# A node network whose first layer is padded to the whole TensorE array

### What does this kernel compute?

```python
def mlp(h, W1, b1, W2, b2):
    return relu(h @ W1 + b1) @ W2 + b2

flow_processed = mlp(flow_total_in, Wf1, bf1, Wf2, bf2)        # 64 hidden, 64 out
flow_total = segment_sum(flow_processed, dest, num_segments=12500)
y = mlp(flow_total, Wn1, bn1, Wn2, bn2)                        # 64 hidden, 32 out
out = layernorm(x + y)
```

### What does the change do?

`wh` becomes 128 by 128: zeros, with the joined 65 by 64 weights in the upper left; column 64 stays zero, and columns 65 to 127 repeat the first 63 columns. The bias becomes a column of 128, with a 1 at row 64 (the ReLU turns zero plus one into the row of ones that the second layer's bias needs, so the fills of the hidden tiles go) and zeros below. `wn2` becomes 128 by 32, zero below row 64, so the repeated hidden rows add nothing. The first layer now reads all 128 rows of the tile of F, whose lower 63 rows `pq_rows` sets to zero; the ReLU works on 128 rows, and the hidden tiles have 128 rows. The flow and the backward sums still use F's 65 rows.

```diff
...
         mu, nis, wt, clear, loads = weight_tiles(sb, w)
-        wh = sb("wh", [H + 1, H])
+        wh, bias_h, wn2_h = sb("wh", [P, P]), sb("bias_h", [P, 1]), sb("wn2_h", [P, C])
         edge_order(nc, nis, clear, loads, weights_in, src, dst, ea3, ea16, edges, Z, Y, consts, thr, thr_h, flags, x, X, bwd_dram)
...
         block_tables(nc, "blocks", below[1], first[1], col, ones, tab_i[1], tab_f[1], off_s, blk_s, less_first_s, loops,
-                     wt, wh, ident)
+                     wt, wh, bias_h, wn2_h, ident)
         node_products(nc, "pq", [(X, C, C, None)], False, [wt["wpq"]], 2 * H, Z, 2 * H, ident)
-        pq_rows(nc, "pqrows", Z, qp_dram, F)
+        pq_rows(nc, "pqrows", Z, qp_dram, YHF)
         flow(nc, go, "flow", s_src, s_dst, s_ea16, qp_dram, bwd_dram, Z, F, wt, ident, col, col2, ones, ones_b,
...
         backward_sums(nc, go, "bwd", bwd_dram, F, col, off_s, blk_s, less_first_s, loops)
-        node_mlp(nc, "mlp", F, X, wt, wh, Z, out)
+        node_mlp(nc, "mlp", YHF, X, wh, bias_h, wn2_h, Z, out)
 
...
 
-def block_tables(nc, tag, below, first, col, ones, tab_i, tab_f, row_off, row_blk, to_row, loops, wt, wh, ident):
+def block_tables(nc, tag, below, first, col, ones, tab_i, tab_f, row_off, row_blk, to_row, loops, wt, wh, bias_h, wn2_h, ident):
 
...
             sem(n) for n in ("iotas", "halved", "totals", "vec", "tables", "stored", "reread"))
-        wf2_turned, wf2_out, joined, wh_out = (sem(n) for n in ("wf2_turned", "wf2_out", "joined", "wh_out"))
+        wf2_turned, wf2_out, joined, wh_out, blank = (sem(n) for n in ("wf2_turned", "wf2_out", "joined", "wh_out", "blank"))
         block = own.enter_context(nc.Block())
...
             nc.vector.tensor_scalar(below[:, 0:NB1], below[:, 0:NB1], float(EP), 0.5, ALU.add, ALU.mult).then_inc(halved, 1)
+            nc.vector.memset(wh[:, :], 0.0).then_inc(blank, 1)
+            nc.vector.memset(wn2_h[:, :], 0.0).then_inc(blank, 1)
+            link(nc.vector.memset(bias_h[:, :], 0.0))
+            nc.vector.memset(bias_h[H:H + 1, :], 1.0).then_inc(blank, 1)
             link(nc.vector.memset(zero[:, :], 0.0))
...
         def _(act):
+            act.wait_ge(blank, 3)
+            nc.scalar.activation(bias_h[0:H, :], wt["bn1"][:, :], ACT.Copy).then_inc(wh_out, 1)
+            nc.scalar.activation(wn2_h[0:H + 1, :], wt["wn2"][:, 0:C], ACT.Copy).then_inc(wh_out, 1)
             act.wait_ge(wf2_turned, 1)
...
             act.wait_ge(joined, 1)
-            nc.scalar.activation(wh[:, :], joined_p[0:H + 1, 0:H], ACT.Copy).then_inc(wh_out, 1)
-            act.wait_ge(wh_out, 1)
+            nc.scalar.activation(wh[0:H + 1, 0:H], joined_p[0:H + 1, 0:H], ACT.Copy).then_inc(wh_out, 1)
+            nc.scalar.activation(wh[0:H + 1, H + 1:P], joined_p[0:H + 1, 0:H - 1], ACT.Copy).then_inc(wh_out, 1)
+            act.wait_ge(wh_out, 4)
 
...
 
-def node_mlp(nc, tag, F, X, wt, wh, tmp, out):
+def node_mlp(nc, tag, F, X, wh, bias_h, wn2_h, tmp, out):
 
...
         sem = Semaphores(nc, own, tag)
-        hid = each("hid", HIDS, [H + 1, G * P])
+        hid = each("hid", HIDS, [P, G * P])
         hid_p, out_p = each("hid_p", HIDS, [P, 512], nc.psum_tensor), each("out_p", OUTS, [P, 512], nc.psum_tensor)
         stat, sd = each("stat", 4, [P, NB]), each("sd", 4, [P, NB])
-        one_set, hid_done, relu_done, out_done, added, vec, var_ready, rooted, normed, written = (sem(n) for n in (
-            "one_set", "hid_done", "relu_done", "out_done", "added", "vec", "var_ready", "rooted", "normed", "written"))
+        hid_done, relu_done, out_done, added, vec, var_ready, rooted, normed, written = (sem(n) for n in (
+            "hid_done", "relu_done", "out_done", "added", "vec", "var_ready", "rooted", "normed", "written"))
         block = own.enter_context(nc.Block())
...
         def _(pe):
-            pe.wait_ge(one_set, HIDS)
             for g in range(len(groups) + 1):
...
                         pe.wait_ge(relu_done, g - HIDS + 1)
-                    nc.tensor.matmul(hid_p[g % HIDS][0:H, 0:n * P], wh[:, :], F[:, b * P:(b + n) * P],
+                    nc.tensor.matmul(hid_p[g % HIDS][:, 0:n * P], wh[:, :], F[:, b * P:(b + n) * P],
                                      start=True, stop=True).then_inc(hid_done, 1)
...
                         last = nc.tensor.matmul(out_p[(g - 1) % OUTS][:, k * C:(k + 1) * C], hid[(g - 1) % HIDS][:, k * P:(k + 1) * P],
-                                                wt["wn2"][:, 0:C], start=True, stop=True)
+                                                wn2_h[:, :], start=True, stop=True)
                     last.then_inc(out_done, 1)
...
                     act.wait_ge(out_done, g - HIDS + 1)
-                nc.scalar.activation(hid[g % HIDS][0:H, 0:n * P], hid_p[g % HIDS][0:H, 0:n * P], ACT.Relu,
-                                     bias=wt["bn1"][:, 0:1]).then_inc(relu_done, 1)
+                nc.scalar.activation(hid[g % HIDS][:, 0:n * P], hid_p[g % HIDS][:, 0:n * P], ACT.Relu,
+                                     bias=bias_h[:, 0:1]).then_inc(relu_done, 1)
                 if quarter < 3 and g == cuts[quarter] + ROOT_LATER:
...
             link = chained(dve, vec)
-            for u in range(HIDS):
-                nc.vector.memset(hid[u][H:H + 1, :], 1.0).then_inc(one_set, 1)
-
             def spread(q):
...
```

### What did one profiled run look like?

How to read it: one execution, slowest core, us unless ns; L and a number is a source line. 1 busy time by engine, 2 the same in 40 slices (tenths; PEclk the granted TensorE clock), 3 DMA queues, 4 the chain that set the end, 5 groups by cost and what they waited for, 6 DMA issues and landing times. The chain is left out here.

```text
span 17511.2 us, 271700 instructions
## 1 busy us (share of the span) xinstructions
PE 10472.6 (60%) x47135; PEld 7878.0 (45%) x47135; DVE 8644.0 (49%) x25215; ACT 3258.8 (19%) x9985; POOL 12147.8 (69%) x12750
## 2 busy tenths in 40 slices
PE   2555555554545455455566666666666666666699
PEld 2444444443444444444344444444444444444498
DVE  4555555556555555555433343333333333333376
ACT  1222222222000000001122222222222222222211
POOL 4777777774777777776377777777777777777700
PEclk7666666666555555555688888888888888888898
DMA  1111111112111111111111111111111111111154
GB/s 44 15 15 15 15 15 15 15 15 71 15 15 15 15 15 15 15 15 12 36 42 42 42 42 42 42 42 42 42 42 42 42 42 42 42 42 42 40 153 120
DMA packets 1841908, 629.29 MB, mean 36 GB/s; under 512 B 1581106, under 2 KB 1684594, under 8 KB 1840952
## 3 DMA queue, kind: packets, MB, share of 16 engines
q0 software_dynamic: 401408, 414.69, 10.6%
q1 hardware_dynamic: 1437374, 214.02, 7.8%
q10 hardware_dynamic: 3098, 0.29, 0.0%
HBM read 512.13 MB, written 149.54 MB: 38 GB/s over the span
## 5 line engine op out<-in xcount | busy, mean ns | idle before, releaser
L931 PE MATMUL conv_agg<-conv_wx,conv_hot 128*128 128x193 f32 (+1 forms) x12544 | 3964.9, 491 | 3989.1 <-DVE conv_wx L871 3989.1
L931 PEld LDWEIGHTS conv_agg<-conv_wx,conv_hot 128*128 128x128 f32 x12544 | 3286.4, 309 | 4667.0 <-DVE conv_wx L871 3533.8
L1275 POOL DMA_INDIRECT backward_rows<-flow_bwd,flow_idx x3136 | 3156.7, 1007 | 959.4 <-issue 955.6
L1286 POOL DMA_INDIRECT flow_qp<-qp_rows,flow_srci x3136 | 3016.0, 962 | 1116.5 <-issue 851.9
L839 POOL DMA_INDIRECT conv_rows<-h_rows,conv_srci x3136 | 2962.9, 945 | 1048.1 <-issue 913.8
L839 POOL DMA_INDIRECT conv_rows<-in_x,conv_srci x3136 | 2966.3, 946 | 1029.3 <-issue 940.2
L1433 PE MATMUL flow_hid_p<-flow_qp,ident 128*128 128x512 f32 x1568 | 1194.2, 853 | 1881.7 <-DMA flow_qp<-qp_rows,flow_srci 1880.3
L863 DVE TENSOR_TENSOR Z<-Z,conv_agg 64x193 f32 (+1 forms) x1568 | 518.7, 331 | 2801.3 <-PE conv_agg L931 2798.9
L871 DVE TENSOR_TENSOR conv_wx<-conv_rows,conv_wgt_p 128x768 f32<-128x768 f32 (+1 forms) x1568 | 1392.1, 888 | 509.0 <-DMA conv_rows<-h_rows,conv_srci 366.3
L1380 ACT ACTIVATE flow_hot_t<-flow_hot_p 128x512 f32<-128x512 f32 x784 | 468.2, 597 | 6139.5 <-PE flow_hot_p L1418 6139.5
L1409 PE MATMUL flow_sum_p<-flow_hot,flow_fwd 128*65 128x128 f32 x6272 | 1037.0, 318 | 826.1 <-ACT flow_fwd L1366 826.1
(11 more groups left out here) (260 smaller groups left out, 13461.6 us busy)
## 6 DMA issues: line engine op xcount, KB each, us to landing
bwd_rows<-backward_rows SPq DMA_DIRECT2D x436, 264.0 KB
conv_rows<-in_x,conv_srci POOLq DMA_INDIRECT x3136
conv_rows<-h_rows,conv_srci POOLq DMA_INDIRECT x3136
flow_qp<-qp_rows,flow_srci POOLq DMA_INDIRECT x3136
backward_rows<-flow_bwd,flow_idx POOLq DMA_INDIRECT x3136
conv_srci<-edges_src SPq DMA_DIRECT2D x1568, 2.0 KB
conv_dsti<-edges_dst SPq DMA_DIRECT2D x1568, 2.0 KB
conv_ea<-edges_ea SPq DMA_DIRECT2D x1568, 6.0 KB
```

The lines of the kernel that those rows point to most:

```text
L931: last = nc.tensor.matmul(agg[u][:, 0:W], hot[u][:, j, :], wx[u][:, j, :], start=(j == 0), stop=(j == T - 1))
L1275: pool.indirect_dma_start(out=bwd_dram[:, :], out_offset=bass.IndirectOffsetOnAxis(ap=idx[u][:, j:j + 1].bitcast(U32), axis=0), in_=bwd[u] ...
L1286: pool.indirect_dma_start(out=qp[u][:, j, :], out_offset=None, in_=qp_dram[:, :], in_offset=bass.IndirectOffsetOnAxis(ap=srci[u][:, j:j + ...
```

### How fast was the old version?

| | before |
|---|---|
| time, median of 3 | 17505.9 us (17496.07 to 17506.3) |
| profiled execution, own time | 17513.01 us |
| span of the profile | 17511.2 us |
| mean granted TensorE clock | 0.713 |
| barrier before the node network ends | about 17408.7 us |
| node network: first-layer records, rows*columns of the weights, streamed | 65*64, 65x512, x48, mean 1048 ns |
| node network: second-layer records | 65*128, 65x32, x196, mean 401 ns |
| ReLU on ScalarE, a group | 682 ns |
| variances and scaling on VectorE, after the last product | 7 us |
| backward sums (to 17408): records | 128*65, 128x128, mean 273 ns |
| product "out2" (8250 to 8300): records | 128*128 and 65*128, 128x96 and 65x96, and 128*128, 128*65, 128x128 |
| product "pq" (8400 to 8500): records | 32*128, 32x128, and 128*32, 128x128 |

### Faster or slower?

The kernel needs nearly the same time, 0.17% less.

| | before | changed |
|---|---|---|
| time, median of 20 runs | 17506.32 us | 17479.51 us |
| lowest to highest | 17496.07 to 17517.1 us | 17460.91 to 17492.4 us |
| span of the profile | 17511.2 us | 17480.5 us |
| node network in the profile, first product to end | 101.3 us | 81.8 us |

The ratio is 0.9983, with a 95% interval of 0.9976 to 0.999: 26.8 us, 0.15%, faster. The spread of the changed kernel is 31 us, wider than the 21 us of before, and that is part of the answer. In the two profiles 19.5 us of the gain lie in the network, and 1.2 us in the fills of the hidden tiles, for which the first product no longer waits. The rest of the 26.8 us is within the spread of the runs.

A forecast was written before the change was run, and what follows sets the result against it. The prediction took TensorE at half clock to bound the last stage: 43.1 us saved at full clock, less weight loads and ScalarE's waits, hidden-tile fills offset by new fills and copies, net some 39 us; 17467 us, 8 in 10 between 17456 and 17508.

The forecast's parts named there:

- The prediction's likelier outcome: Whole kernel: faster by over 0.2%, below 17470.9 us, chance 0.57.
- the network is bound by TensorE: Last stage: ScalarE and VectorE wait for TensorE's chain, 3.75 us per group of four blocks at clock 0.50.
- the fill of the array: Both layers' products: weights padded to 128*128 would keep the clock at 2.4 GHz, since being busy does not separate the stretches.
- The saving of a clock held throughout: Node network: 23 of 25 groups, 86.2 us of chain, become 43.1 us; net some 39 us less.
- the fills that went: Start of the last stage: removed fills of the hidden tiles save about 1 us.
- wider first-layer weight load: First layer: gives back up to 0.05 us a group, about 1 us.
- second-layer load that might not halve: Second-layer records, bound by their weight load: gives back 1 to 2 us.
- ScalarE's three waits: Three square roots waiting for VectorE's variances: some 0.7 us each reaches TensorE's chain, about 2 us given back.
- The other outcome that the prediction priced: Last stage: zeros or short streams count for little, clock stays 0.50, only the wider load is left, about 17508 us.

### Why was the prediction right in its time, and wrong in how it came about?

The prediction forecast 17467 us, from 17456 to 17508, since the padded shapes would keep TensorE's clock at 2.4 GHz through the whole node network. The changed kernel took 17479.5 us, 26.8 us (0.15%) less than before. The direction was right, and padding can hold the clock, as forecast; that it would hold to the end was wrong, and the gain was two thirds of the forecast 39 us. The prediction's likelier outcome, a gain of over 0.2% with a chance of 0.57, did not come; the chance for less than 0.2% either way was 0.41.

**Main cause of the gain and of what is missing from it.** The padding does keep the granted clock at 1.00, but in the profiled run only until TensorE stood still behind ScalarE. In the profiled run the clock was 1.00 for some nine of the 25 groups, at 1.75 us each; then a stop of 1.15 us came, the clock fell to 0.50 (1.2 GHz) and never rose again, and the other groups took 3.42 us each. With the square roots two groups later, so that no ReLU waits behind them, the clock was 1.00 in all 25 groups and the kernel took 17453.3 us, 48.9 us less than the kernel before on the same chip. So the stops and the clock lost at them cost 48.9 - 26.8 = 22 us, nearly as much as the change brought. With the rows alone put back to 65 the clock fell in the second group, and 11.4 us of gain were left, most of them by a second effect: 128 columns in both layers let a weight load overlap running products.

**Before, the network is bound by TensorE, at half clock though always busy: right.** In the kernel before, 86 us of the network's 101.3 us were such products.

**That the fill of the array, not busy time, decides whether the clock stays at 1.00: right as far as the rows go, open for the columns.** With both layers put back to 65 rows, and 128 columns kept, the clock fell in the second group (17490.8 us, in every run between 17487.6 and 17500.0). With 128 rows kept and the first layer put back to 64 columns, nearly the same number of cells in that layer, it stayed at 1.00 in the profiled run, through three stops of 0.6 us. The backward sums, with 128 rows and 65 columns, ran at 1.00 too. But that profiled run, 17468.6 us, was the fastest of ten with a median of 17490.7 us, and its second layer filled 128 rows and 128 columns, so one trace does not show that columns count for nothing. The added work may be on zeros: with columns 65 to 127 zero the clock held through two of three stops, and the time was 17474.2 us, 27.9 us less than before, as much as with the repeated weights (26.8 us). The Trainium skill's page "TensorE: Matmul & The Clock Gate", Part 1, says that the gate goes by how busy TensorE has recently been. The trace agrees where a stop precedes the fall; it does not fit the kernel before, where TensorE was busy 20.00 of 20 us at 0.50, so here busy time in the profile and what holds the clock are not the same thing.

**The saving of a clock held throughout, 39 us net, or 41 us without the 2 us for ScalarE's waits: too small.** It was 48.9 us with the stops gone. Of that 101.3 - 55.1 = 46.2 us lie in the network and 1.2 us in the fills that went, which the prediction had at about 1 us; the last 1.5 us are within what such runs differ. The prediction halved the group of 3.75 us and then gave back 2 to 3 us for a wider first-layer weight load and a second-layer load that might not halve. The wider load cost nothing: at half clock the first layer's two records took 1.90 us with 64 columns and 1.87 us with 128. And the group took not half of 3.75 us but 1.75 us. When both layers use 128 columns, the second layer's first weight load runs under the first layer's products; with 64 and 128 columns it waits almost until they are through, and the load unit is idle for 1.61 us at half clock, 0.81 us at full. With the first layer put back to 64 columns, and the clock at 1.00, a group took 2.01 us. The same overlap works at half clock: with 65 rows and 128 columns a group took 3.42 us and not 3.75, and the network 92.9 us and not 101.3. Whether it takes equal columns, or 128 columns in the first layer, these runs don't separate. The same page of the Trainium skill, Part 3, "The mechanism", says that a weight load is pulled ahead of running products when its row group does not conflict with theirs or when it goes to the background weight buffer; from traces it adds that a load overlaps them only when the row group differs. The traces here differ from that last rule: both layers used the same 65 rows, or the same 128, and the load still ran ahead when both had 128 columns.

**ScalarE's three waits, 0.7 us each: the step that failed.** The prediction saw that ScalarE's waits for VectorE's variances would reach TensorE, and priced them as lost time alone. With the clock held, one costs 1.43 us in the chain, so three cost 4.3 us; the larger price, a clock that falls at a stop and doesn't come back, was left out. In the changed kernel's profile it fell at the first stop; in that of the kernel with zero columns it fell at the third, after two equal ones had passed. Each quarter of six groups costs 6 x (3.42 - 1.75) = 10 us at the lower clock, so the time of a run depends on where the clock is lost. This fits the changed kernel's spread of 31 us, which became 8 us without the stops. It also fits that six of its 20 runs took 17460.9 to 17463.1 us: a clock that survives all three stops should give about 17462 us (an estimate: 17453.3 us, 4.3 us for the stops, and the 4.1 us by which the kernel before was slower on that chip). That the runs divide this way is argued from two traces, not shown run by run; nor is it known why five runs took 17489 to 17492 us, which comes near the 17495 us that a clock lost at the start would give by the same reckoning (17490.8 + 4.1).

**The other outcome that the prediction priced, a clock at 0.50 throughout and 17508 us: its price was wrong.** With 65 rows, 128 columns and the clock down from the second group, the kernel took 17490.8 us, 11.4 us less than before and not more. Of these, 8.4 us are the network's, by the overlap, and 1.2 us the fills.

So the forecast came near by luck, because two errors of opposite sign met: the saving at a clock held throughout was 8 us better than forecast (48.9 against 41), and the stops cost 22 us in place of 2.

### What carries over to other kernels?

Where TensorE is busy all the time at a granted clock of 0.50, try the full 128 rows, with zeros if need be, and compare the pace of a whole group, not the busy share. When a stage becomes twice as fast, look for every wait that another engine has in its own order and could hide until now: here one short stop per quarter cost more than the stop itself, since the clock went with it. Where two products alternate, try the same full number of columns in both, and look whether the next weights load under the running product.

### What was not expected of the hardware?

- A clock once lost stayed lost: 51 us of unbroken work with 128*128 weights (51.00 of 51.00 us busy) at 0.50, while the same sequence at 1.00 held it for 43 us. During four first-layer records in a row with 128*64 weights, 3.63 us, it did come back, in one trace.
- Equal stops had unequal effects: 1.2 us of idle TensorE left the clock at 1.00 twice and took it the third time in one run, and took it at the first in another. Stops of 0.6 us left it at 1.00 three times in a third run.
- Zeros count: with 63 rows of zeros streamed through and zero weights beside the real ones the clock held at 1.00 for 41 us and through two stops, and without these rows it fell within the second group.
- The pace of eight small second-layer records with 128 columns changed from 1.85 to 1.55 us at the same clock, when the first layer's weights before them were widened from 64 to 128 columns.
